# Reordering projection chunks in two attention steps, and spreading the first half of a second layer norm over more output tiles

### Which function is being tuned?

```python
x = x + attn(layernorm(x), wq, bq, wk, bk, wv, bv, wo, bo)
x = x + ffn(layernorm(x), proj1, proj1_bias, proj2, proj2_bias)

def attn(x, ...):                       # T = C = 2048, H = 16, KV = 4, D = 128
    q = rope(x @ wq.T + bq); k = rope(x @ wk.T + bk); v = x @ wv.T + bv
    scores = einsum(q, k) * D ** -0.5 + tril(ones(T, T))
    return einsum(softmax(scores), v) @ wo.T + bo

def ffn(x, ...):
    return gelu(x @ proj1.T + proj1_bias) @ proj2.T + proj2_bias
```

### Which lines change?

In steps 2 and 3 the projection's chunks are issued behind the values products of the step; before, that was so in step 2 alone. In steps 4 to 6 they stay ahead of them. In the output projection the first half's 16 chunks of the second norm are done one or two in an iteration over 12 iterations (2, 1, 1, four times), where they were done two in an iteration over 8.

```diff
-                    if p > 2 and u < NU and fill(u)[p] > 0:
+                    if p >= LAG and u < NU and fill(u)[p] > 0:
                         project(u, p)
                     if g >= LAG:
                         values(g - LAG)
-                    if p == 2 and u < NU and fill(u)[p] > 0:
+                    if 2 <= p < LAG and u < NU and fill(u)[p] > 0:
                         project(u, p)
...
-                if NC_ + 5 <= n < NC_ + 13:
-                    norm2(v, 0, 2 * (n - NC_ - 5))
-                    norm2(v, 0, 2 * (n - NC_ - 5) + 1)
+                if NC_ + 5 <= n < NC_ + 17:
+                    k, i = divmod(n - NC_ - 5, 3)
+                    if i == 0:
+                        norm2(v, 0, 4 * k)
+                    norm2(v, 0, 4 * k + i + 1)
```

### What does the profiler show before the change?

One profiled execution on the slowest core, in us unless ns is written; L12 is line 12 of the kernel. 1 busy time (PEld: TensorE's weight loads), 2 busy tenths in 40 slices (PEclk: granted clock), 3 DMA queues, 4 the chain that ended last, 5 costly groups with the idle time before them and its releaser, 6 DMA issues.

```text
span 2901.8 us, 41105 instructions; the slowest of 8 cores (2895.9 to 2901.8 us)
## 1 busy us (share of the span) xinstructions
PE 2846.4 (98%) x16029; PEld 1422.7 (49%) x16352; DVE 845.4 (29%) x1387; ACT 822.0 (28%) x788; POOL 168.2 (6%) x319
## 2 busy tenths in 40 slices
PE   7999999999999999999999999999999999999999
PEld 2456666666665444444444444444444444444444
DVE  5436565565554685211011011011011011011001
ACT  4557777777784112100100100100100100100100
POOL 1000000000000000000000000000000000000000
PEclk9999999999999999999999999999999999999999
DMA  9310000000006497444444444479444444444465
GB/s 230 89 23 9 16 9 16 16 9 16 9 14 178 78 191 159 79 75 78 74 79 74 79 75 78 75 164 221 78 75 78 75 78 75 78 75 78 76 113 132
DMA packets 61817, 233.83 MB, mean 81 GB/s; under 512 B 6848, under 2 KB 7104, under 8 KB 59584
## 3 DMA queue, kind: packets, MB, share of 16 engines
q0 software_dynamic: 44928, 163.60, 35.3%
q1 hardware_dynamic: 14256, 59.12, 6.4%
q10 hardware_dynamic: 2448, 8.47, 0.7%
HBM read 369.57 MB, written 25.17 MB: 136 GB/s over the span
## 4 chain that ended last, share of the span: by engine, by line
PE 93%; DMA 3%; DVE 2%; issue 2%; ACT 1%; DVEq 0%; SPq 0%; ACTq 0%
PE psD L1359 30%; PE psS L1393 15%; PE psSS L1393 15%; PE pv L940 8%; PE sc L901 7%; PE psQ L918 7%; PE psD L1215 4%; PE psk L490 2%; PE psvt L509 2%; DMA r1b<-xT 1%; PE psT L884 1%; DMA r1T<-r1b 1%; DMA xst<-x_t 1%; PE psN L377 1%; PE psS L468 0%
## 5 line engine op out<-in xcount | busy, mean ns | idle before, releaser
L1359 PE MATMUL psD<-xb,w_bf 128*128 128x512 bf16 x4013 | 882.8, 380 | 6.4 <-DVE r1b L1305 2.0
L1359 PEld LDWEIGHTS psD<-xb,w_bf 128*128 128x128 bf16 x4096 | 401.1, 98 | 486.7 <-issue 4.8
L1411 ACT ACTIVATE hblk<-psD,small_s 128x1024 bf16<-128x1024 f32 x128 | 142.6, 1114 | 1500.9 <-PE psD L1359 1500.8
L1393 PE MATMUL psS<-hblk,w_bf 128*128 128x512 bf16 x2006 | 449.8, 379 | 2.2
L1393 PE MATMUL psSS<-hblk,w_bf 128*128 128x512 bf16 x1977 | 443.0, 379 | 2.1
L940 PE MATMUL pv<-v,pr 128*128 128x129 bf16 x4096 | 325.6, 220 | 8.2 <-DVE on L1047 4.2
L940 PEld LDWEIGHTS pv<-v,pr 128*128 128x128 bf16 x4096 | 272.0, 97 | 124.0 <-issue 28.1
L1393 PEld LDWEIGHTS psS<-hblk,w_bf 128*128 128x128 bf16 x2048 | 200.2, 98 | 241.8
L1436 DVE TENSOR_TENSOR r1acc<-psS,r1acc 128x1024 f32<-128x1024 f32 x48 | 58.8, 1225 | 887.2 <-PE psS L1393 887.2
L1393 PEld LDWEIGHTS psSS<-hblk,w_bf 128*128 128x128 bf16 x2016 | 197.4, 98 | 237.7
L999 ACT ACTIVATE pr<-sc,up_b 128x1024 bf16<-128x1024 f32 x256 | 282.6, 1115 | 106.0 <-PE sc L901 105.6
(11 more groups left out here) (109 smaller groups left out, 1163.0 us busy)
## 6 DMA issues: line engine op xcount, KB each, us to landing
w_bf<-p_t POOLq DMA_DIRECT2D x256, 512.0 KB, 5.1
xst<-x_t SPq DMA_DIRECT2D x16, 1024.0 KB, 9.9
w_bf<-wo_t POOLq DMA_DIRECT2D x32, 512.0 KB, 5.3
outT<-r1b SPq DMA_DIRECT2D x31, 512.0 KB, 8.8
w_bf<-wq_t POOLq DMA_DIRECT2D x16, 512.0 KB, 5.4
r1acc<-xT SPq DMA_DIRECT2D x16, 512.0 KB, 15.8
r1b<-xT SPq DMA_DIRECT2D x16, 512.0 KB, 9.3
r1T<-r1b ACTq DMA_DIRECT2D x16, 512.0 KB, 7.8
```

Source lines behind the costliest of these rows:

```text
L1359: last = t.matmul(psh[n % 2][:, ns * 512:(ns + 1) * 512], tile(w)[:, c * 128:(c + 1) * 128], xn2_cols(hf, c, ns), start=(c == 0), stop=(c ...
L1393: last = t.matmul(pso2[n % 2][:, ns * 512:(ns + 1) * 512], tile(w)[:, hc * 128:(hc + 1) * 128], hblk[:, o:o + 512], start=(hc == 0), stop= ...
L1411: a.activation(hblk[:, hc * TH:(hc + 1) * TH], psh[n % 2][:], AF.Gelu, bias=b1f[:, k:k + 1]).then_inc(h_gelu)
```

### How fast was the old version?

| | before |
|---|---|
| time, median of 3 runs | 2902.94 us (2901.93 to 2965.62) |
| the profiled execution's own time | 2903.32 us |
| its span on the slowest core | 2901.8 us |
| spans of the 8 cores | 2895.9 to 2901.8 us |
| TensorE (PE) busy | 2846.4 us, 98% |
| VectorE (DVE) busy | 845.4 us, 29% |
| ScalarE (ACT) busy | 822.0 us, 28% |
| values products (L940) waiting for the division (L1047) | 4.2 us in 16 waits |
| output projection (L1215) waiting for the residual (L1305) | 2.8 us in 2 waits |
| feed-forward (L1359) waiting for the residual (L1305) | 2.0 us in 1 wait |

### What happened to the run time?

The edit hardly moved the run time (-0.32%).

| | before | after |
|---|---|---|
| time, median of 6 runs each | 2902.43 us (2900.05 to 3253.0) | 2892.18 us (2891.57 to 2985.64) |
| ratio after / before, 95% interval | | 0.9968 [0.9952, 0.9983] |
| the profiled execution's span, slowest core | 2901.8 us (core 6) | 2890.3 us (core 2) |
| first scores to first product of the output projection, slowest core / median of 8 | 712.5 / 712.3 us | 698.0 / 697.8 us |
| from there to the first feed-forward product | 228.3 / 224.4 us | 230.9 / 226.1 us |

The kernel became 0.3% faster: some 14.5 us came from attention, and the stages behind it gave part of that back.

What follows compares the result with a forecast made beforehand. The prediction took TensorE, busy for 98% of the span, as the bound. It summed 2902.9 - 12.5 (attention) + 3 (second norm) = 2893.4 and forecast 2893.5 us, range 2887 to 2901.

Steps and rivals of the forecast that it cites:

- Some 0.25 us are lost inside the group, and the table of waits shows only part of it.: Attention, the eight values products after VectorE's division: they take 0.87 us against 0.62, losing some 0.25 us.
- attention's term, 12.5 us: Attention: projection chunks hide the wait between units; 10.5 us from 42 full units, about 2 us from 6 halved ones.
- The sixteenth chunk now stands behind the residual that ends late: Second norm, before the feed-forward: its last chunk is ready at about 1131.0, 4.3 us later than the first product before.
- I charge 3 us: Second norm: cost put down for the 4.3 us delay, as an earlier middle may bring transfers forward by 1.5 us.
- If the 0.25 us only shifts to another wait on ScalarE's exponentials.: Attention, strongest counter-case: no gain there, the norm's delay of 3 to 4 us remains, about 2906.5 us; no chance given.

### Why was the prediction right, and where its terms were off?

The main cause of the gain is that TensorE no longer waits, once in each unit, for VectorE's division between a unit's last values product and the next unit's first. Attention fell from 712.3 to 697.8 us, with the cores within 0.4 us of one another on either side. With the reordering alone attention took 697.8 us and the kernel 2886 us against 2902. With no reordering, but two projection chunks moved from step 3 to step 4, attention took 697.2 us and the kernel 2884 us. So it is the work between the two products that counts, and not their order.

- **"Some 0.25 us are lost inside the group, and the table of waits shows only part of it."** The group is the eight values products that open a unit. This was right, and it carries the forecast. In the table of waits the division cost 4.2 us; the values products as a whole lost 5.8 us of idle time and 8.0 us of busy time. The Trainium skill, "Perfetto Trace Analysis", section "Identifying the Most-Contended Engine", warns that the busy share of matmuls does not tell how near they are to their limit. The trace agrees: TensorE was 98% busy before and after, with 14.5 us of attention gone.

- **The size of attention's term, 12.5 us.** It measured 14.5 us. It was composed of 42 units at 0.25 us, nothing for twelve more that have a norm matmul in the gap, and about 2 us from the six units with half a projection. Taken from each unit's second group of values products to the next unit's, on the slowest cores of the two profiles, the 42 gave 11.3 us, the twelve 1.1 us, the six 2.2 us and the last three units 0.1 us. So the term was low in two places. Of the twelve, two units gave 0.4 us each, where nothing had been put down; and of the 42, two gave 0.6 us each. The last three units kept their waits, as forecast.

- **"The sixteenth chunk now stands behind the residual that ends late."** This is the last of the second norm's 16 chunks, which the feed-forward waits for. The mechanism was right, and its size too: the first feed-forward product began 6.11 us after that residual, where it had begun 1.43 us after it, 4.7 us more against 4.3 forecast. With the chunk one iteration earlier it was 1.42 us again, no core waited for the norm's rows, and the kernel took 2884 us.

- **"I charge 3 us" for the norm.** Between the slowest cores of the two profiled executions that was about right: the output projection took 2.6 us longer (228.3 to 230.9) and the feed-forward 0.6 us (1775.0 to 1775.6). Against the reordering without the spread norm it is too little: the means of the runs differ by some 6 us (2886 to 2892), though their intervals overlap a little. The sum had left out what the pause costs afterwards: on the slowest core of the full change the granted clock was 0.51 for 4.8 us behind it, 12 matmuls where 24 fit, which is 2.4 us more. The slowest core of the kernel before had a slow stretch there too (0.61 in the 4.4 us behind a wait of 2.00 us), so this cost hardly shows when those two cores are compared. The charge had also been lowered by 1.5 us for transfers that an earlier middle would bring forward. The runs show little of that: with the spread norm, but its last chunk earlier, the output projection took 223.7 us in the median of the cores, and 224.0 us with the norm as before.

- **"If the 0.25 us only shifts to another wait on ScalarE's exponentials."** This did not happen. The waits named for the exponentials were 0.2 us before and after, and, since a wait can hide in busy time, the stage is the better witness: attention kept the whole 14.5 us.

The sum came out nearer the result (2893.5 us forecast, 2892.18 measured) than its terms were, and that is luck, since two errors cancelled: attention took 2.0 us less than forecast, and the norm cost more than the 3 us charged.

What stays open is why the spread norm cost only about 3 us in the kernel without the reordering (2904.5 and 2905.0 us, two runs) and some 6 us with it. It is not a matter of the slowest core alone. In the mean of all eight cores and of the runs, the spans were 2897.0 us before and 2898.4 us with the spread norm alone, 1.4 us more, but 2881.9 us with the reordering alone and 2886.8 us with both, 4.9 us more. In the profiled executions six cores waited for the norm's rows with both (1.6 to 4.9 us), and five of them came back at a lower clock (0.50 to 0.66 in the next 4.4 us); with the spread norm alone five waited (3.0 to 5.1 us) and three came back so. What made the difference was not tested.

### What carries over to other kernels?

Where a matmul group waits for another engine once in every round, compare the group's length with that of its neighbours (0.87 against 0.62 us here): the loss can sit in the busy time, where no table of waits names it. Independent work moved into the gap took it away here, whether by another order or by other counts in the same order. When work is spread over a longer stretch to relieve an engine, look at the last piece: it may now stand behind whatever is late at the stretch's end. Here the next stage's first matmul waited up to 4.9 us for one chunk behind a late residual, and the clock that TensorE came back to cost some 2.4 us more.

### What did the runs show that was not expected?

A pause does not always cost the clock. With the spread norm alone one core stood for 3.3 us before the feed-forward and came back at a granted clock of 1.00, with a feed-forward of 1773.3 us; another stood for 5.1 us and had 0.52 in the next 4.5 us, with 1775.4 us. In the kernel before, a wait of 2.00 us was followed by 0.61 on one core, and a wait of 1.97 us by 1.00 on another. So the price of a pause of some microseconds is its length, and on some cores up to 2.4 us more.

Moving two chunks and leaving the order alone, a change of two lists, gave 2884 us: the smallest edit tried was as fast as any.
